# Four-layer graph network: edge rows side by side, other forms of the statistics, and a new split of the node work in layer 1

## The diff under test

- Four consecutive edges of a group lie in one partition of the row tables (`group_rows`), so that a partition's four rows of 512 bytes are one run in HBM. The edge attributes keep the old order (`attr_rows`); the maps of edge rows follow the new order.
- The small statistics operations become operations with two tensor inputs (against tiles of constants). Where the root is refined on VectorE, the negative mean is not formed; the refinement multiplies the mean by -1 itself.
- In the layer-1 stage (`l1n`) GpSimd forms both the product with the gain and the sum with the shift row; the node roots, before a power on GpSimd, are formed by ScalarE and VectorE, and ScalarE normalises all 8 tiles of a block where GpSimd did the eighth. The last also holds for layer 2 (`l2n`).
- The gate's addition of 1 moves from each group of layer 2's second half into the second softmax.
- In the first stage the order of a few steps changes; the layer-1 and layer-2 stages get new `AT` numbers.

```diff
@@ statistics
+        def negative_mean(v, sm, st, tiles):
+            return v.scalar_tensor_tensor(out=sm[:, NMEAN, 0:tiles], in0=means(st), scalar=-1.0, in1=unit[:, 0:tiles],
+                                          op0=ALU.mult, op1=ALU.mult)
+        def variance(v, sm, st, tiles):
+            return v.scalar_tensor_tensor(out=sm[:, VAR, 0:tiles], in0=squares(st), scalar=1.0 / C, in1=eps[:, 0:tiles],
+                                          op0=ALU.mult, op1=ALU.add)
@@ group_rows
-                "(w p c) -> p w c", w=EW, p=P)
+                "(p w c) -> p w c", w=EW, p=P)
@@ refine_root
-            v.tensor_tensor(sm[:, NB, :], sm[:, NMEAN, :], sm[:, RSTD, :], ALU.mult).then_inc(signal, 1)
+            v.scalar_tensor_tensor(out=sm[:, NB, :], in0=means(st), scalar=-1.0, in1=sm[:, RSTD, :], op0=ALU.mult,
+                                   op1=ALU.mult).then_inc(signal, 1)
@@ NodeNorms, stats0 (stats2 alike)
-                    negative_mean(self.st[0][h], sm)
-                    v.tensor_scalar(sm[:, VAR, :], squares(self.st[0][h]), 1.0 / C, EPS, ALU.mult, ALU.add
-                                    ).then_inc(self.var_ready[0], 1)
+                    if self.on_pool:
+                        negative_mean(v, sm, self.st[0][h], W)
+                    variance(v, sm, self.st[0][h], W).then_inc(self.var_ready[0], 1)
@@ NodeOuts
+                self.tiles = W if roots_on_act else W - 1
@@ NodeOuts, normalise on ScalarE
-                    for t in range(W - 1):
+                    for t in range(self.tiles):
@@ NodeOuts, GpSimd
-                steps = {"O_ROOTH": lambda i, h: root(i, h, 0, self.nh, self.u),
-                         "O_ROOT3": lambda i, h: root(i, h, 1, self.n3, self.x3)}
+                steps = {}
+                if not self.roots_on_act:
+                    steps = {"O_ROOTH": lambda i, h: root(i, h, 0, self.nh, self.u),
+                             "O_ROOT3": lambda i, h: root(i, h, 1, self.n3, self.x3)}
                 if self.gain_on_pool:
                     steps["O_GAIN"] = self.gain(g)
+                if self.h2_on_pool:
+                    steps["O_H2"] = self.shift(g)
+            def shift(self, eng):
+                def form_h2(i, h):
+                    eng.wait_ge(self.gain_ready, i * U + h + 1)
+                    eng.tensor_tensor(self.u[h][:, :, :], self.u[h][:, :, :], wide(hrrows), ALU.add
+                                      ).then_inc(self.h2_ready, 1)
@@ layer 1
-            outs = NodeOuts("l1n", phase, ctx, 0, groups, (0, 2, 4), True)
+            outs = NodeOuts("l1n", phase, ctx, 0, groups, (0, 2, 4), True, 4, True, False, True)
-            AT = dict(INDEX=0.000, GATHER=0.658, LOAD=1.146, STATS=0.845, NORM=1.411, TURN=1.406, RELU=1.680, XW=1.580,
...
+            AT = dict(INDEX=0.000, GATHER=0.769, LOAD=0.902, STATS=0.382, NORM=0.982, TURN=0.943, RELU=1.132, XW=1.294,
...
-                    v.tensor_scalar(small[h][:, NMEAN, :], means(st[h]), -1.0, None, ALU.mult)
-                    v.tensor_scalar(small[h][:, VAR, :], squares(st[h]), 1.0 / C, EPS, ALU.mult, ALU.add
-                                    ).then_inc(var_ready, 1)
+                    variance(v, small[h], st[h], EW).then_inc(var_ready, 1)
@@ layer 2
-            AT = dict(INDEX=0.000, GATHER=0.380, GATHER2=0.615, LOAD=0.149, TURN=0.904, GAIN=1.498, STH=3.357, FEAT=1.122,
...
+            AT = dict(INDEX=0.089, GATHER=1.641, GATHER2=2.125, LOAD=1.897, TURN=0.926, GAIN=1.252, STH=1.245, FEAT=1.211,
...
@@ layer 2, second half, ScalarE
-                    act.wait_ge(loaded_g[h], 16 * (i + 1))
-                    act.activation(gate[h][:, :], gate[h][:, :], ACT.Identity, bias=1.0).then_inc(lift_ready, 1)
@@ second softmax, ScalarE
-                        act.activation(gate[:, :], gate[:, :], ACT.Tanh).then_inc(gate_ready, 1)
+                        act.activation(gate[:, :], gate[:, :], ACT.Tanh).then_inc(gate_link, 1)
+                        act.wait_ge(gate_link, 1)
+                        act.activation(gate[:, :], gate[:, :], ACT.Identity, bias=1.0).then_inc(gate_ready, 1)
```

More of the change, by code:

```diff
@@ L182, in bass_gnn @@
         half = sb("half", [P, 2 * EW])
+        eps = sb("eps", [P, 2 * EW])
+        eps_sq = sb("eps_sq", [P, 2 * EW])
+        unit = sb("unit", [P, 2 * EW])
         src_i = sb("src_i", [P, T], I32)
@@ L226, in bass_gnn @@
             edge_in = sb("edge_in", [P, L], I32, ctx)
+            in_tile = sb("in_tile", [P, L], I32, ctx)
+            tile_of = sb("tile_of", [P, L], I32, ctx)
             after = sb("after", [P, 1], F32, ctx)
@@ L319, in _ @@
                 act.preload_act_table_set("natural_log_exp_and_others")
[L320 to L323, removed]
                 act.wait_ge(count_ready, 1)
@@ L329, in _ @@
                 act.activation(guess2[:, :], guess[:, :], ACT.Square).then_inc(guessed, 1)
+                act.wait_ge(parts_ready, 1)
+                for k, dst in enumerate((bias3, biassi, biashr, bias1)):
+                    for j in range(3):
+                        act.dma_start(dst[j:j + 1, :], part[:, k, j, :]).then_inc(spread, 16)
                 act.wait_ge(spread, 16 * 12)
@@ L339, in _ @@
                 g.memset(half[:, :], -0.5).then_inc(pool_ok, 1)
+                g.memset(eps[:, :], EPS)
+                g.memset(eps_sq[:, :], EPS * EPS)
+                g.memset(unit[:, :], 1.0)
                 g.wait_ge(pool_ok, 3)
@@ L387, in _ @@
             def _(v):
-                ch = Chain(v, link, 46)
+                ch = Chain(v, link, 50)
                 v.memset(blank[:, :], 0.0).then_inc(blanked, 1)
@@ L395, in _ @@
                 ch.mark(v.memset(line[:, :, :], 0.0))
+                v.wait_ge(mapped, 3)
+                ch.mark(v.tensor_scalar(in_tile[:, :], edge_in[:, :], P - 1, 2, ALU.bitwise_and, ALU.logical_shift_left))
+                ch.mark(v.tensor_scalar(tile_of[:, :], edge_in[:, :], 7, EW - 1, ALU.logical_shift_right,
+                                        ALU.bitwise_and))
+                ch.link(v.tensor_scalar(edge_in[:, :], edge_in[:, :], 9, 9, ALU.logical_shift_right,
+                                        ALU.logical_shift_left))
+                ch.link(v.tensor_tensor(edge_at[:, :], edge_in[:, :], in_tile[:, :], ALU.add))
+                ch.link(v.scalar_tensor_tensor(out=edge_at[:, :], in0=edge_at[:, :], scalar=float(N), in1=tile_of[:, :],
+                                               op0=ALU.add, op1=ALU.add))
                 v.wait_ge(edges_in, 16 * len(target_list))
@@ L443, in _ @@
                 v.sem_inc(count_ready, 1)
+                v.wait_ge(guessed, 3)
+                ch.link(v.scalar_tensor_tensor(out=guess2[:, :], in0=guess2[:, :], scalar=-0.5, in1=count[:, :],
+                                               op0=ALU.mult, op1=ALU.mult))
+                v.scalar_tensor_tensor(out=tabs[:, 3, :], in0=guess2[:, :], scalar=1.5, in1=guess[:, :], op0=ALU.add,
+                                       op1=ALU.mult).then_inc(dinv_ready, 1)
                 ch.mark(v.tensor_copy(left[:, 0, :], rows[:, 0, :]))
@@ L454, in _ @@
                 v.sem_inc(parts_ready, 1)
[L456 to L460, removed]
                 v.tensor_copy(wqkv[:, :, :], ps[0][:, 0:3 * C].rearrange("p (k c) -> p k c", k=3))
@@ L523, in squares, with scaled_eps @@
             return st[:, :, :].rearrange("p k (t s) -> p (k t) s", t=2)[:, :, 2]
+        def negative_mean(v, sm, st, tiles):
[4 more added lines that the diff above has]
+                                          op0=ALU.mult, op1=ALU.add)
+        def scaled_eps(v, sm, st, tiles):
+            return v.scalar_tensor_tensor(out=sm[:, EPS2, 0:tiles], in0=squares(st), scalar=EPS / C,
+                                          in1=eps_sq[:, 0:tiles], op0=ALU.mult, op1=ALU.add)
         def inverse_root(g, link, at, sm, tiles, ready, signal, factor=None):
@@ L547, in group_rows, with attr_rows @@
             return t.rearrange("e c -> (e c)")[bass.ds(g * EG * width, EG * width)].rearrange(
+                "(p w c) -> p w c", w=EW, p=P)
+        def attr_rows(g):
+            return attr_e.rearrange("e c -> (e c)")[bass.ds(g * EG * 16, EG * 16)].rearrange(
                 "(w p c) -> p w c", w=EW, p=P)
@@ L805, in vector @@
             def vector(self, v):
-                def negative_mean(st, sm):
-                    v.tensor_scalar(sm[:, NMEAN, :], means(st), -1.0, None, ALU.mult)
                 def stats0(i, h):
@@ L836, in stats2 @@
                     ch.link(pair_stats(v, su, self.u[h], W))
-                    negative_mean(su, sm)
+                    if self.on_pool:
+                        negative_mean(v, sm, su, W)
                     v.scalar_tensor_tensor(out=sm[:, VAR, :], in0=squares(su), scalar=1.0 / C, in1=sm[:, EPS2, :],
@@ L846, in vector @@
                         steps[n] = lambda i, h, k=k: refine_root(
-                            v, self.newton_link[k], i * U + h + 1, self.small[k][h], self.guessed[k],
```

(33 more changed lines are left out.)

39 lines of the change are left out of this document (18 added, 21 removed).

## What the kernel has to compute

```python
edge_index = jnp.stack([src, dst])
h = jnp.maximum(_layernorm(x, axis=-1), 0.0)
x = x + _L0_gnn_ref(h, ...)      # attention: softmax over the edges of a target, plus h @ Wres.T
h = jnp.maximum(_layernorm(x, axis=-1), 0.0)
x = x + _L1_gnn_ref(h, ...)      # segment_sum((h @ W)[src] * (edge_attr @ edge_w), dst) + b
h = jnp.maximum(_layernorm(x, axis=-1), 0.0)
x = x + _L2_gnn_ref(h, ...)      # two layer norms, attention, max pooling, gates, elu
h = jnp.maximum(_layernorm(x, axis=-1), 0.0)
x = x + _L3_gnn_ref(h, ...)      # relu of a normalised convolution with self loops
return x
```

## Baseline

| | us |
|---|---|
| median of 3 executions | 4165.94 (4152.17 to 4169.63) |
| the profiled execution | 4164.12, span 4162.4 |
| VectorE (DVE) busy | 3182.2 (76%) |
| TensorE (PE) busy | 2982.3 (72%) |
| ScalarE (ACT) busy | 2675.8 (64%) |
| GpSimd (POOL) busy | 2523.5 (61%) |
| moved over HBM | 815 MB, 588,476 packets, 94,711 of them under 512 B and 375,400 under 2 KB |

### One profiled run, no edit

How to read it: one execution, slowest core, us unless ns; L and a number is a source line. 1 busy time by engine, 2 the same in 40 slices (tenths; PEclk the granted TensorE clock), 3 DMA queues, 4 the chain that set the end, 5 groups by cost and what they waited for, 6 DMA issues and landing times. The chain is left out here.

```text
span 4162.4 us, 62182 instructions
## 1 busy us (share of the span) xinstructions
PE 2982.3 (72%) x15381; PEld 2033.7 (49%) x15381; DVE 3182.2 (76%) x7823; ACT 2675.8 (64%) x6241; POOL 2523.5 (61%) x2463
## 2 busy tenths in 40 slices
PE   3777772677875888888886999989973878633333
PEld 2444441455553566666664555555542666432332
DVE  5999996788997899999996877787766777533333
ACT  2988982577886688787776777787762766400000
POOL 3777770677774666666664655566630333477777
PEclk9999996788887889998997989999986998755555
DMA  3777773899886455555555556666654888643332
GB/s 106 251 245 240 246 246 111 236 258 260 284 279 236 124 190 194 185 198 189 180 193 170 189 197 202 200 225 201 204 178 146 248 241 243 182 122 120 113 121 80
DMA packets 588476, 815.08 MB, mean 196 GB/s; under 512 B 94711, under 2 KB 375400, under 8 KB 588328
## 3 DMA queue, kind: packets, MB, share of 16 engines
q1 hardware_dynamic: 528144, 724.07, 53.7%
q0 software_dynamic: 56448, 88.63, 7.8%
q10 hardware_dynamic: 3768, 1.08, 0.1%
HBM read 460.47 MB, written 356.25 MB: 196 GB/s over the span
## 5 line engine op out<-in xcount | busy, mean ns | idle before, releaser
L573 POOL DMA_INDIRECT l_xin<-t_n,l_index x588 | 656.0, 1116 | 204.3 <-issue 179.6
L573 POOL DMA_INDIRECT l_xin<-in_x_dram,l_index x392 | 452.4, 1154 | 177.4 <-issue 121.7
L2255 ACT ACTIVATE l_hT<-ps 128x1024 f32<-128x1024 f32 x49 | 50.2, 1024 | 483.8 <-PE ps L2270 483.8
L529 POOL TENSOR_TENSOR l2b_small<-l2b_small,half 128x4 f32<-128x4 f32 x98 | 116.1, 1184 | 353.9 <-DVE l2b_small L2153 353.9
L1488 POOL DMA_INDIRECT row_map<-edge_row,scat_i x196 | 206.4, 1053 | 173.3 <-POOLq L81 106.0
L573 POOL DMA_INDIRECT l_xin<-t_x,l_index x196 | 212.7, 1085 | 109.7 <-issue 60.4
L1493 POOL DMA_INDIRECT smap_i<-row_map,src_i x196 | 215.8, 1101 | 71.2 <-issue 65.6
L579 POOL DMA_INDIRECT out_dram<-l_res,l_index x196 | 205.1, 1046 | 65.8 <-issue 57.9
L529 POOL TENSOR_TENSOR l1n_small<-l1n_small,half 128x8 f32<-128x8 f32 x98 | 168.0, 1714 | 83.9 <-DVE l1n_small L1059 83.7
L2276 PE MATMUL ps<-w,l_total 128*128 128x128 f32 x392 | 101.7, 441 | 162.5 <-DVE l_total L2298 162.5
L2269 PE MATMUL ps<-ident,l_xin 128*128 128x128 f32 x196 | 84.4, 431 | 185.4 <-DMA l_xin<-t_n,l_index 185.4
(11 more groups left out here) (385 smaller groups left out, 10449.4 us busy)
## 6 DMA issues: line engine op xcount, KB each, us to landing
l0n_x<-in_x_dram SPq DMA_DIRECT2D x49, 512.0 KB, 5.4
hd_e<-l_hT SPq DMA_DIRECT2D x98, 256.0 KB, 5.0
t_x<-l0n_x SPq DMA_DIRECT2D x49, 512.0 KB, 6.0
t_n<-l0n_n SPq DMA_DIRECT2D x49, 512.0 KB, 6.4
l0m_x<-in_x_dram SPq DMA_DIRECT2D x49, 512.0 KB, 8.1
t_x<-l0m_x SPq DMA_DIRECT2D x49, 512.0 KB, 6.0
t_n<-l0m_n SPq DMA_DIRECT2D x49, 512.0 KB, 3.0
l1n_x<-t_x SPq DMA_DIRECT2D x49, 512.0 KB
```

Of the source, the lines that this page charges most:

```text
L529: g.tensor_tensor(sm[:, RSTD, t], sm[:, VAR, t], half[:, t], ALU.pow).then_inc(link, 1)
L573: g.indirect_dma_start(out=dst[:, w, :], out_offset=None, in_=table, in_offset=bass.IndirectOffsetOnAxis(ap=index[:, w:w + 1], axis=0), bo ...
```

## Forecast, written ahead of the run

No single engine was taken to bound the whole kernel. Gains of 30 us in layer 1, 35 to 40 in layer 2's second half, 15 in layer 0 and 20 in layer 2, about 105, gave 4060 us, range 3970 to 4155.

## Measured

Change in run time: +2.1%.

The changed kernel takes 4244.57 us (median of 4 executions, 4242.34 to 4257.38) against 4162.26 us in the same comparison: a ratio of 1.0206, with an interval of 1.0175 to 1.0237. It is slower by about 2% (1.8 to 2.4), outside the forecast's range and on its other side.

What follows compares the result with a forecast made beforehand.

Steps and rivals of the forecast that it cites:

- the load only changes engines: Layer-1 stage: VectorE falls to about 14.2 us, ScalarE rises to about 16.0; turn gains 0.6 us, 30 us over 49 turns.
- VectorE's work was to fall from 16.0 to 14.2 us a turn: Layer-1 stage: bias addition and negative means leave VectorE, six small root operations of 0.17 us join it.
- Deleting the negative mean: Layer-1 stage: removes a VectorE operation of 1.08 us for 512 elements, evidently a stall, and three smaller of about 0.17 us.
- the term of minus 1.26 us a turn: Layer-1 stage: the bias addition is taken from VectorE, saving it 1.26 us a turn.
- The strongest way to the other side: Layer 1: fullest engine ScalarE waits for VectorE's refinement, 1.5 us more a turn; other gains halved, about 4200 us; slower 0.09.
- The second half of layer 2: Rows side by side halve VectorE's wait of some 79 us for softmax-weight loads: 35 to 40 us gained.
- Layer 0, 15 us forecast: Layer-0 stages: deleted negative means save about 0.34 us a turn on a busy VectorE, 15 us.
- Layer 2's new order: Layer 2: new step order together with ungated gathers gains an estimated 20 us.
- layer 3 stayed: The kernel's end, where GpSimd's gathers and scatters follow each other, was to stay unchanged.

## Looking back

### Why the prediction was wrong

The forecast was 4060 us, in a range of 3970 to 4155; the kernel took 4244.57 us against 4162.26. The main cause: the new split and the new step order of layer 1 made its turn a chain of waits across engines, and the stage grew from 923 to 1053 us, while the other stages together took 50 us less in the same two profiles, some 35 of which repeat. With layer 1's split and order undone and everything else kept, the kernel took 4114.5 us, 130 us less than the change and 1.5% less than the kernel before. The step of the forecast that failed is the one from busy times to the turn: "So the load only changes engines; I give the turn 0.6 us".

What came back as parts of it were undone in layer 1. The second to fourth rows each add a step to the row before; the last row is the full return to the split and order of before, in layer 1 alone:

| in layer 1 | kernel, us | stage, us |
|---|---|---|
| the change | 4244.6 | 1053.0 |
| the edge rows' steps, from their statistics on, one lane (one turn) later, so no wait for the gathers | 4217.1 | 1016.8 |
| the nodes' ReLU ahead of the edge rows' root on ScalarE | 4197.4 | 987.4 |
| the bias addition back on VectorE | 4171.7 | 961.2 |
| all of it undone: addition on VectorE, node roots and eighth tiles on GpSimd, old order | 4114.5 | 909.1 |

The kernel before itself read 4162 to 4173 us in the comparisons that these times come from, so a difference of ten microseconds between two rows would say nothing.

Point by point:

- **VectorE's work was to fall from 16.0 to 14.2 us a turn, and did not.** It was busy 609.34/36 = 16.9 us a turn before (1500 to 2150 us) and about 568.63/33.5 = 17.0 us after (1500 to 2200 us). The 16.0 was read from a stretch that holds some of layer 2; in layer 1 alone VectorE was already busy 94% of the time. The bias addition of 1.26 us left VectorE, but GpSimd, now with two passes of 2.4 and 2.6 us over the node block in a turn, stalls VectorE's operations with two operands in SBUF. The subtraction of the edge rows rose from 0.75 to 1.44 us.
- **Deleting the negative mean was to save its 1.08 us, and saved little.** It was read as a stall, rightly, but deleting a stalled instruction hands the stall on: the variance behind it, 0.16 us before, took 1.07 us after, and 1.10 us with the old split and order and the negative mean still gone.
- **That the load only changes engines, so that the turn gains 0.6 us, failed, and it is the step that turned the sign.** The forecast compared busy times of engines and not the chain through one turn. ScalarE's work came out as forecast, 537.24/33.5 = 16.0 us a turn; but the turn became 20.9 us while VectorE, the busiest engine before, was busy only 81%. One loop went through the gather: indices copied, 5.8 us of gather issue, 5.5 us until VectorE took the rows, statistics in the middle of VectorE's turn. A second went through the edge rows' root on ScalarE, the nodes' ReLU behind it and TensorE. TensorE waited 80.8/32 = 2.5 us each time for that ReLU, and its granted clock averaged 0.82 of full speed, a mix of its levels of 1.2 and 2.4 GHz; the 16 matmuls of one product took 3.3 us on average, and 2.5 us (clock 0.89) once the ReLU stood ahead of the root. How strongly the place of a step counts was seen on the kernel before: with its edge statistics at 0.400 of the turn instead of 0.845 it took 4620.6 us.
- **The addition on GpSimd is a loss by itself.** With split and order undone and only this addition moved, the kernel took 4179.6 us instead of 4114.5. So the term of minus 1.26 us a turn had the wrong sign: the move costs about 65 us over 49 turns.
- **The strongest way to the other side, 4200 us, had the right sign and another mechanism.** It had ScalarE as the fullest engine, waiting for VectorE's refinement, at 1.5 us a turn. ScalarE was busy 77% (537.24 of 700 us), less than VectorE, and waited for the refinement only 2.1 us in those 700, though 102.2 us for the stalled variance of the edge rows. The turn grew by 2.8 us (20.9 against 18.1) through the gather's loop, the loop through root, ReLU and TensorE, and GpSimd's stalls.
- **The second half of layer 2, 35 to 40 us forecast, gave 20.8,** and 18 to 34 in the profiles of all kernels with the new code. The wait for the softmax weights shrank (64.4 to 51.0 us of 300), as forecast; but half of it was taken for gone, and a fifth went. Whether the longer packets or the gate's addition, which left the same stage, did it is not separated. The stage also lasts 447 us, not the 370 that the forecast reckoned with.
- **Layer 0, 15 us forecast, is not confirmed.** The two profiles differ by 18.5 us, nearly all in its second half, but that half took 579 us, 16 less than in the kernel before, in a kernel that differs from it by one step number of layer 1 alone. So the agreement is luck, and no run shows what the deleted negative means are worth there.
- **Layer 2's new order, 20 us forecast, gave 2,** within a scatter of 25 us between kernels that share it. The first stage gave 9.5 us, which the forecast did not count, and layer 3 stayed, as said.

Not settled: how the last 52 us of the table's stage column divide between node roots, eighth tiles and the order that remained. VectorE is busy 93 and 94% of the time on both sides of that step. With the addition back but the new order, its subtraction takes 2.01 us where it takes 0.87 with everything undone, and the six root steps for the nodes take about 1.0 us that are gone there (0.33 us of negative means come instead); the variance takes 0.39 instead of 1.10. Nor is it settled how far loops and stalls overlap: the addition back on VectorE gave 50 us with both loops still closed (4194.4 us), 26 us with both cut. The new split in the order of before, with places chosen anew for its root steps, took 4437.4 us, but a refinement put late held ScalarE there for 6 us a turn, so that run does not price the roots.

### What to carry to other kernels

A step that moves to an idle engine pays only if nothing in the same turn waits for it and its run there does not hold up the engine that it left: follow one turn from a step to its own next occurrence, through every engine that executes in order, and add up the durations and landings; where that sum comes near the turn's length, busy shares do not tell the time. When one loop is cut, look for the next before forecasting the whole gain. And a small instruction with a long time is a symptom of its neighbour on another engine: take away the neighbour, or the next instruction inherits the wait.

### What was not expected of the hardware

- Operations of four elements in a partition took 1.4 us beside GpSimd's pass over 1024, and 0.16 us alone; a subtraction of 512 elements took 2.0 to 2.8 us instead of 0.68. The batch-norm statistics, with one input, kept their time inside the same GpSimd addition (0.76 us for a pair, with the edge rows' steps one lane later and the ReLU ahead of the root). One input alone does not spare an operation, though: the kernel before's negative mean of four elements, which reads one tensor, took 1.41 us beside GpSimd's product and 0.17 us without it.
- In layer 1's turn, from the end of the last gather's issue to the start of the subtraction that waits for it passed 5.5 us (1713.48 to 1718.99), about as long as the issue of all four (5.8 us).
- 207,000 fewer packets, at the same 815 MB, changed layer 0's first half by 0.4 us and layer 3 by 0.4 us; what gained was layer 2's second half, where VectorE waited for loads, and there the gate's addition left too.
